# A recurrence and a sweep without 1 - z, and a one-hot matrix built on another engine

**Profile.** How to read it: one execution, slowest core, us unless ns; L and a number is a source line. 1 busy time by engine, 2 the same in 40 slices (tenths; PEclk the granted TensorE clock), 3 DMA queues, 4 the chain that set the end, 5 groups by cost and what they waited for, 6 DMA issues and landing times. The chain is left out here.

```text
span 330.1 us, 7973 instructions; the slowest of 8 cores (321.4 to 330.1 us)
## 1 busy us (share of the span) xinstructions
PE 273.9 (83%) x2065; PEld 256.7 (78%) x2065; DVE 215.3 (65%) x1046; ACT 208.8 (63%) x790; POOL 92.3 (28%) x210
## 2 busy tenths in 40 slices
PE   5069999999999999999999689929947948917955
PEld 4059998998899999999999589919947938917944
DVE  0159999999888998989998435614532523615384
ACT  1158998998899999999887355503621622412752
POOL 2125534446455453442423100000000000303261
PEclk9569999999999999999999779967995996976999
DMA  4469300212000000000000000000000000000002
GB/s 117 103 158 225 106 4 1 76 24 49 18 4 2 2 3 2 2 1 3 3 1 2 2 2 0 2 8 13 8 5 7 12 8 10 8 8 4 1 0 65
DMA packets 19443, 8.80 MB, mean 27 GB/s; under 512 B 4512, under 2 KB 19376, under 8 KB 19376
## 3 DMA queue, kind: packets, MB, share of 16 engines
q1 hardware_dynamic: 18000, 7.39, 9.2%
q10 hardware_dynamic: 1376, 0.66, 0.9%
HBM read 6.60 MB, written 1.05 MB: 23 GB/s over the span
## 5 line engine op out<-in xcount | busy, mean ns | idle before, releaser
L1085 PE MATMUL bank<-xa_s,w_t 128*128 128x128 f32 x384 | 68.3, 285 | 1.0 <-DVE pre_s L835 0.6
L1085 PEld LDWEIGHTS bank<-xa_s,w_t 128*128 128x128 f32 x384 | 57.1, 198 | 2.7 <-DVE pre_s L835 1.3
L477 POOL TENSOR_TENSOR zw_s<-z_s,w_s 128x128 f32<-128x128 f32 x64 | 29.2, 457 | 67.8 <-ACT z_s L571 67.6
L1085 PE MATMUL bank<-w_s,w_t 128*128 128x128 f32 x258 | 43.9, 293 | 0.0
L683 ACT ACTIVATE r<-bank 128x128 f32<-128x128 f32 x38 | 10.5, 277 | 44.7 <-PE bank L1085 44.7
L585 ACT ACTIVATE h_a<-x_res,rs_a 128x128 f32<-128x128 f32 x64 | 30.8, 483 | 9.5 <-DVE rs_a L802 9.5
L1085 PEld LDWEIGHTS bank<-w_s,w_t 128*128 128x128 f32 x258 | 33.7, 190 | 1.5 <-DVE w_s L849 0.2
L505 POOL TENSOR_TENSOR x_res<-x_res,h_own 128x256 f32<-128x256 f32 x4 | 3.1, 802 | 93.1 <-DMA h_own<-h_rows 93.1
L829 DVE SCALAR_TENSOR_TENSOR hn_s<-bank,bcol,r_s 128x128 f32<-128x128 f32 x64 | 22.3, 349 | 10.4 <-ACT r_s L562 5.9
L1120 PE MATMUL bank<-ident,score 128*128 128x128 f32 x64 | 17.9, 280 | 12.5 <-DVE junk L808 12.5
L787 DVE BATCH_NORM_STATS2 st_a<-x_res 128x6 f32<-128x128 f32 x64 | 18.4, 289 | 14.8 <-DMA x_res<-in_x_dram 14.8
(11 more groups left out here) (185 smaller groups left out, 786.3 us busy)
## 6 DMA issues: line engine op xcount, KB each, us to landing
x_res<-in_x_dram SPq DMA_DIRECT2D x15, 256.0 KB, 6.4
adj_s<-in_adj_dram SPq DMA_DIRECT2D x1, 512.0 KB, 15.9
adjn_scr<-low_s SPq DMA_DIRECT2D x1, 512.0 KB, 3.2
out_dram<-o_s SPq DMA_DIRECT2D x4, 128.0 KB, 1.8
h_own<-h_rows SPq DMA_DIRECT2D x24, 16.0 KB, 1.8
x_res<-in_x_dram SPq DMA_DIRECT2D x2, 128.0 KB, 7.9
w<-in_L_gnn_W_dram SPq DMA_DIRECT2D x2, 128.0 KB, 2.7
w_nat<-in_L_gnn_W_ih_dram ACTq DMA_DIRECT2D x1, 192.0 KB, 5.2
```

Of the source, the lines that this page charges most:

```text
L477: g_.tensor_tensor(zw_s[:, :], z_s[:, :], w_s[:, t % 2, :], ALU.mult).then_inc(zo_done, 1)
L1085: return mm(out_, l, r, start=start, stop=True, skip_group_check=True)
```

**Starting point.**

| what | value |
|---|---|
| time, median of 3 runs | 333.11 us |
| profiled execution, slowest core (core 2) | span 330.1 us |
| TensorE (matmul) busy | 273.9 us, 83% |
| VectorE busy | 215.3 us, 65% |
| ScalarE busy | 208.8 us, 63% |
| GpSimd busy | 92.3 us, 28% |
| GRU steps, starts of r at 77.58 and 79.95 us | 2.37 us apart |
| GRU steps, starts of r at 121.59 and 124.20 us | 2.61 us apart |
| 50 to 150 us: granted TensorE clock | 1.00 |
| 50 to 100 us: TensorE, VectorE, ScalarE, GpSimd busy | 49.3, 46.2, 44.6, 24.6 us |
| r of the sweeps (both lanes) | 38 instructions, so 19 sweeps |
| `pick` on VectorE | 64 instructions, median 342 ns |
| `omz_s` on ScalarE, 60 to 200 us | 50 instructions, mean 310 ns |
| `m_s` on VectorE | 64 instructions, 272, 278 and 420 ns (least, median, most) |

**Computes.**

```python
h = relu(layernorm(x))
# layer 0, one step per graph
score = x @ pool_p / norm(pool_p)
vals, idx = top_k(score, 128)
x_hat = x[idx] * tanh(vals)[:, None]
r = sigmoid(x_hat @ W_ir.T + b + W @ W_hr.T + b)
z = sigmoid(...)
n = tanh(x_hat @ W_in.T + b_in + r * (W @ W_hn.T + b_hn))
W = (1.0 - z) * n + z * W
out = A @ (x @ W)
# layer 1, node i, h is updated row by row
x_par = norm_adjT[:, i] @ h
r, z = sigmoid(...x..., ...x_par...)
hc = tanh(x @ W_coux.T + b_coux + x_par * r @ W_couh.T + b_couh)
h[i] = z * x_par + (1.0 - z) * hc
# layers 2 and 3 (a graph convolution with an MLP, one with a layer norm) are untouched
```

**Modification.** 1 - z is no longer computed on ScalarE. In the GRU, m_s now holds (z - 1) n, one VectorE instruction with a scalar and two tensors; the state is zw - m, and the r sum uses a negated copy of the weight, made once. In the sweeps, z1 is read in the same way, zx1 also gets a minus sign, the sums over links and the rows kept are negated, and the users subtract. `picks` moves from VectorE to GpSimd, behind `gate_z` and ahead of `rstd_b` and `rstd_a` in each round. The counts of the gates' semaphore go from 4 to 3 per sweep.

```diff
@@ GpSimd
+            def picks(t):
+                u = t % UN
+                pool.wait_ge(rk, t + 1)
+                pool.wait_ge(th_done, t + 1)
+                need(pool, xa_ps, t - UN + 1)
+                g_.tensor_scalar(pick[:, u, :], iota[:, :], cnt[:, u, :], th[:, u, :], ALU.is_equal, ALU.mult).then_inc(pick_done, 1)
...
-            pipeline(T, [(GRU, gate_z), (GRU + 5, own(rstd_b)),
+            pipeline(T, [(GRU, gate_z), (6, picks), (GRU + 5, own(rstd_b)),
...
-                g_.tensor_tensor(x_two(p), x_two(p), two(h_own, p), ALU.add).then_inc(s_x1h, 1)
+                g_.tensor_tensor(x_two(p), x_two(p), two(h_own, p), ALU.subtract).then_inc(s_x1h, 1)
@@ ScalarE
+                a.activation(whr_neg[:, :], w_t[:, W_HH, :], ACT.Copy, scale=-1.0).then_inc(s_neg, 1)
...
-                need(act, omz_done, t)
+                need(act, m_done, t)
...
-                act.wait_ge(z_done, t + 1)
-                need(act, m_done, t)
-                a.activation(omz_s[:, :], z_s[:, :], ACT.Copy, scale=-1.0, bias=1.0).then_inc(omz_done, 1)
...
-            def gate_omz(it, lane):
-                act.wait_ge(s_gate[lane], after(it + 1, Z_GATE))
-                need(act, s_state[lane], after(it, M))
-                a.activation(omz1[:, lane, :], z1[:, lane, :], ACT.Copy, scale=-1.0, bias=1.0).then_inc(s_gate[lane], 1)
...
                 gate_r(it, 1)
-                gate_omz(it, 0)
                 gate_z(it, 1)
                 candidate(it, 0)
-                gate_omz(it, 1)
@@ VectorE
-                v.tensor_scalar(pick[:, u, :], iota[:, :], cnt[:, u, :], th[:, u, :], ALU.is_equal, ALU.mult).then_inc(pick_done, 1)
...
-                v.tensor_tensor(m_s[:, :], omz_s[:, :], n_s[:, :], ALU.mult).then_inc(m_done, 1)
+                v.scalar_tensor_tensor(out=m_s[:, :], in0=z_s[:, :], scalar=1.0, in1=n_s[:, :], op0=ALU.subtract,
+                                       op1=ALU.mult).then_inc(m_done, 1)
...
-                v.tensor_tensor(w_s[:, (t + 1) % 2, :], m_s[:, :], zw_s[:, :], ALU.add).then_inc(w_ready, 1)
+                v.tensor_tensor(w_s[:, (t + 1) % 2, :], zw_s[:, :], m_s[:, :], ALU.subtract).then_inc(w_ready, 1)
...
-                    v.tensor_tensor(xp[:, lane, :], base[:, lane, :], bX[lane][:, 0:P], ALU.add).then_inc(s_state[lane], 1)
+                    v.tensor_tensor(xp[:, lane, :], base[:, lane, :], bX[lane][:, 0:P], ALU.subtract).then_inc(s_state[lane], 1)
...
-                v.tensor_tensor(zx1[:, lane, :], z1[:, lane, :], bX[lane][:, 0:P], ALU.mult).then_inc(s_state[lane], 1)
+                v.scalar_tensor_tensor(out=zx1[:, lane, :], in0=bX[lane][:, 0:P], scalar=-1.0, in1=z1[:, lane, :],
+                                       op0=ALU.mult, op1=ALU.mult).then_inc(s_state[lane], 1)
...
-                v.tensor_tensor(m1[:, lane, :], omz1[:, lane, :], hc1[:, lane, :], ALU.mult).then_inc(s_state[lane], 1)
+                v.scalar_tensor_tensor(out=m1[:, lane, :], in0=z1[:, lane, :], scalar=1.0, in1=hc1[:, lane, :],
+                                       op0=ALU.subtract, op1=ALU.mult).then_inc(s_state[lane], 1)
@@ TensorE
-                    add(bR[:, 0:P], w_t[:, W_HH, :], m_s[:, :]).then_inc(r_ps, 1)
+                    add(bR[:, 0:P], whr_neg[:, :], m_s[:, :]).then_inc(r_ps, 1)
```

More of the change, by code:

```diff
@@ L96, in graph_layers @@
         w_t = sb("w_t", [P, 13, P])
+        whr_neg = sb("whr_neg", [P, P])
         w1 = sb("w1", [P, 2, P])
@@ L150, in graph_layers @@
         hn_s, pre_s, zw_s = sb("hn_s", [P, P]), sb("pre_s", [P, P]), sb("zw_s", [P, P])
-        omz_s, m_s = sb("omz_s", [P, P]), sb("m_s", [P, P])
+        m_s = sb("m_s", [P, P])
         wn_s = sb("wn_s", [P, 2, P])
@@ L161, in graph_layers @@
         gate_in = sb("gate_in", [P, 2, LANES, 3, P])
-        xp, r1, rx, z1, omz1, hc1, zx1, m1 = (sb(n, [P, LANES, P]) for n in (
-            "xp", "r1", "rx", "z1", "omz1", "hc1", "zx1", "m1"))
+        xp, r1, rx, z1, hc1, zx1, m1 = (sb(n, [P, LANES, P]) for n in (
+            "xp", "r1", "rx", "z1", "hc1", "zx1", "m1"))
         h_rows = sb("h_rows", [P, LANES, NBK, P])
@@ L180, in graph_layers @@
         s_wt_ps, s_wt_sb = sem("w_turned"), sem("w_turned_copied")
+        s_neg = sem("negated_weights")
         s_setp, s_rb = sem("setup_vector_step"), sem("r_biases_ready")
@@ L201, in graph_layers @@
         hn_done, pre_done, zo_done = sem("hn_scaled"), sem("n_input_ready"), sem("zw_ready")
-        m_done, w_ready, omz_done = sem("omz_n_ready"), sem("w_ready"), sem("omz_ready")
+        m_done, w_ready = sem("n_part_ready"), sem("w_ready")
         wt_ps, wn_sb = sem("w_new_turned"), sem("w_new_copied")
@@ L216, in graph_layers, with after, gated @@
         s_sum, s_gate, s_state = lane_sems("sums_ready"), lane_sems("gates_ready"), lane_sems("states_ready")
-        R_SUM, Z_SUM, TURNED, C_SUM = R_GATE, Z_GATE, OMZ, CAND = XP, RX, ZX, M = 1, 2, 3, 4
-        def after(sweeps, result):
-            return 4 * (sweeps - 1) + result if sweeps > 0 else 0
+        R_SUM, Z_SUM, TURNED, C_SUM = XP, RX, ZX, M = 1, 2, 3, 4
+        R_GATE, Z_GATE, CAND = 1, 2, 3
+        def after(sweeps, result, steps=4):
+            return steps * (sweeps - 1) + result if sweeps > 0 else 0
+        def gated(sweeps, result):
+            return after(sweeps, result, 3)
         s_hown = sem("states_out")
@@ L314, in skipped @@
                 for s, steps in done:
-                    eng.wait_ge(s, m * SWEEPS + k - 1 if steps == 1 else after(m * SWEEPS + k, steps))
+                    eng.wait_ge(s, m * SWEEPS + k - 1 if steps == 1 else after(m * SWEEPS + k, steps, steps))
                     eng.sem_inc(s, (SWEEPS - k) * steps)
@@ L687, in gate_z @@
                 need(act, s_state[lane], after(it, ZX))
-                need(act, s_gate[lane], after(it, OMZ))
+                need(act, s_state[lane], after(it, M))
                 a.activation(z1[:, lane, :], bZC[lane][:, 0:P], ACT.Sigmoid).then_inc(s_gate[lane], 1)
-            def gate_omz(it, lane):
-                act.wait_ge(s_gate[lane], after(it + 1, Z_GATE))
-                need(act, s_state[lane], after(it, M))
-                a.activation(omz1[:, lane, :], z1[:, lane, :], ACT.Copy, scale=-1.0, bias=1.0).then_inc(s_gate[lane], 1)
             def candidate(it, lane):
@@ L839, in new_m @@
                 dve.wait_ge(n_done, t + 1)
-                dve.wait_ge(omz_done, t + 1)
+                dve.wait_ge(z_done, t + 1)
                 need(dve, r_ps, t + 1)
-                v.tensor_tensor(m_s[:, :], omz_s[:, :], n_s[:, :], ALU.mult).then_inc(m_done, 1)
+                v.scalar_tensor_tensor(out=m_s[:, :], in0=z_s[:, :], scalar=1.0, in1=n_s[:, :], op0=ALU.subtract,
+                                       op1=ALU.mult).then_inc(m_done, 1)
             def new_w(t):
@@ L939, in _ @@
                              (GRU, chain(new_m)), (1, chain(aggregate_a)), (GRU, chain(new_w)),
-                             (6, chain(picks)), (5, chain(score_a)),
+                             (5, chain(score_a)),
                              (GRU + 2, own(x1)), (GRU + 3, own(stats_b)), (GRU + 4, own(aggregate_b)),
@@ L950, in xp_sum @@
                 if k > 0:
-                    v.tensor_tensor(xp[:, lane, :], base[:, lane, :], bX[lane][:, 0:P], ALU.add).then_inc(s_state[lane], 1)
+                    v.tensor_tensor(xp[:, lane, :], base[:, lane, :], bX[lane][:, 0:P], ALU.subtract).then_inc(s_state[lane], 1)
                 elif m > 0:
-                    v.tensor_tensor(base[:, lane, :], xc_block(1, m, lane), far_cols(lane, m), ALU.add).then_inc(s_state[lane], 1)
+                    v.tensor_tensor(base[:, lane, :], xc_block(1, m, lane), far_cols(lane, m), ALU.subtract).then_inc(s_state[lane], 1)
                 else:
@@ L961, in times_gates @@
                 it = m * SWEEPS + k
-                dve.wait_ge(s_gate[lane], after(it + 1, R_GATE))
+                dve.wait_ge(s_gate[lane], gated(it + 1, R_GATE))
                 dve.wait_ge(s_state[lane], after(it + 1, XP))
                 v.tensor_tensor(rx[:, lane, :], r1[:, lane, :], (base if k == 0 else xp)[:, lane, :], ALU.mult).then_inc(s_state[lane], 1)
-                dve.wait_ge(s_gate[lane], after(it + 1, Z_GATE))
+                dve.wait_ge(s_gate[lane], gated(it + 1, Z_GATE))
                 dve.wait_ge(s_sum[lane], after(it + 1, TURNED))
@@ L968, in times_gates @@
                     need(dve, s_h[lane], m)
-                v.tensor_tensor(zx1[:, lane, :], z1[:, lane, :], bX[lane][:, 0:P], ALU.mult).then_inc(s_state[lane], 1)
+                v.scalar_tensor_tensor(out=zx1[:, lane, :], in0=bX[lane][:, 0:P], scalar=-1.0, in1=z1[:, lane, :],
+                                       op0=ALU.mult, op1=ALU.mult).then_inc(s_state[lane], 1)
             def kept_out(m, k, lane):
                 it = m * SWEEPS + k
-                dve.wait_ge(s_gate[lane], after(it + 1, CAND))
-                dve.wait_ge(s_gate[lane], after(it + 1, OMZ))
```

(18 more changed lines are left out.)

**After the run.** The edit cost 2.2% of the run time.

The changed kernel takes 341.68 us, the median of 4 runs (339.9 to 343.19), beside 333.28 us for the kernel before on the same chip: a ratio of 1.022, 95% interval 1.016 to 1.029. So it is slower, clear of the noise, and by more than my 335.0 us said; whether the loss is over 2% the interval leaves open. Medians here are over all executions of a kernel, while a ratio leaves out executions with one half of the chip at a lower clock or over 1.5% above the fastest, so it need not be the quotient of the medians. The profiled execution has a span of 341.0 us on core 3, which is now the slowest; before it was core 2 with 330.1 us.

The account below looks back on a forecast made before the run. The recurrence was taken as bound by its chain r, hn, pre, n, m, or by ScalarE's copies in 2.61 us steps. 333.1 + 3.6 + 0.5 + 0.3 - 1.9 = 335.6, taken as 335.0 us, range 331.2 to 338.5.

Parts of the forecast that it names:

- my 335.0 us: Whole kernel: forecast time after the change, slower than before; chance of slower 0.63.
- I expect about 0.12 us on some 30 chain-bound steps, 3.6 us.: Recurrence: the pick on GpSimd starts beside candidate product m and stretches it, 3.6 us in all.
- The m of 0.42 us: Recurrence, kernel before: m beside a one-input GpSimd pass took 0.42 us instead of 0.28, cited for the stretch.
- A pick of about 0.35 us also ends at the edge of the next GpSimd work ...: 0.5 us.: GpSimd queue: the pick ends just as work preparing the normalization every second step begins, costing 0.5 us.
- The edge: GpSimd queue in the recurrence: where a 0.35 us pick meets the next normalization work; priced at 0.5 us.
- Taking the subtraction off ScalarE and the pick off VectorE brings the recurrence nothing.: Recurrence: n starts when pre ends either way, and the pick precedes work with slack, so no gain.
- Over 19 sweeps that is 1.9 us.: Sweeps: without the subtraction z comes 0.16 us earlier, the candidate product about 0.10; gain 1.9 us.
- the scaled product zx, expected at 0.35 us: Sweeps: the scaled product lengthens from 0.29 to 0.35 us and uses up the rest of the gain.
- The negated weight copy, up to 0.3 us.: Start of the kernel: making the negated weight copy costs up to 0.3 us once.
- The range.: Whole kernel: forecast time between 331.2 and 338.5 us.
- The 331.5 us named for the other side: Whole kernel: the pick's pass misses m, leaving only the sweeps' gain, 331.5 us; chance of faster 0.26.

Follow-up runs that it names:

- the one with the eight forms run on GpSimd: Kernel before the change, plus eight forms of an elementwise instruction three times over on GpSimd behind the recurrence, results unread; sweeps 109.9 us, no whole time given.
- the one with spare picks where the other power follows: Changed kernel with the pick back on VectorE, plus an unread GpSimd pick every second graph, ahead of the normalization's power; 345.33 us, ratio 1.040.

**Why the prediction was wrong.**

The cause of the slowdown is one wait in VectorE's queue. The pick (the one-hot matrix) takes 0.91 us on GpSimd, so the power that GpSimd computes behind it, for the next graphs' normalization, ends late, in a step read from the trace 0.53 us after hn has started. VectorE's product of mean and rstd (the reciprocal deviation) waits for that power between hn and pre, on the recurrence's path, in every second step, and for finished graphs in every eighth. The time from hn to pre grows by 8.4 us over the 64 steps (mean of eight cores), which is all of the recurrence's growth from 159.1 to 167.4 us. With only those products moved behind the new state, the pick still at 0.90 us on GpSimd, the steps take 159.1 us again and the whole kernel 331.2 us, a ratio of 0.992 (0.986 to 0.998) to the kernel before. That is a balance: 1.8 us of the gain between hn and pre could have been had without the change, and m to the next r takes 1.6 us more than before it.

- **"I expect about 0.12 us on some 30 chain-bound steps, 3.6 us."** This step failed. The idea was that the pick on GpSimd would stretch m, which starts beside it. It does start beside it, within 0.03 us, yet m takes 0.30 us, not 0.40: on average 0.298 us in the changed kernel and 0.282 with the pick back on VectorE. That is about 1 us over the 64 steps, and in the changed kernel all gaps of the loop other than hn to pre together don't grow. The m of 0.42 us from which the 0.12 was taken is the only one of 64 in that trace above 0.30; two others that ran beside an instruction of the same kind took 0.274 and 0.277 us, having started 0.2 us behind it. One row was taken for a rule and carried over to an instruction of another form. The state's sum w is stretched more, 0.339 against 0.292 us, and the next r doesn't need it last. The Trainium skill, in "GPSIMD Engine Reference", Key points, says that GpSimd shares its SBUF interfaces with VectorE and contends with VectorE instructions of two SBUF inputs. The stretched m and w agree with that rule; it was not what set the time.

- **"A pick of about 0.35 us also ends at the edge of the next GpSimd work ...: 0.5 us."** This is the term that was mis-sized: the mechanism was the one that decided, and its price was 8.4 us, not 0.5. The prediction names no row for the 0.35 us; the nearest it shows is the 0.29 us of a one-input instruction on GpSimd that selects by position. The pick measured 0.91 us in the loop and 0.80 where GpSimd had no other work. Of that, the comparison makes 0.35 us (the same form with add takes 0.45) and the two scalars read from SBUF 0.16 (with constants 0.64). In the same page of the Trainium skill, in Engine selection, one-input work on GpSimd is called roughly line-rate. The measurements differ by form, from 0.30 us for add and multiply with constants to 0.80 us for the pick, and they decide. The edge was also passed before the change: in the even steps of the kernel before, hn to pre took 0.46 us, in the odd ones 0.38. So a later power went onto the path at once, and the powers of finished graphs, which the prediction didn't name, are caught as well. 32 useless picks added only where the other power follows cost 13.0 us, 32 added in the other rounds 3.6 us, 2.1 of it in the eighth steps.

- **Taking the subtraction off ScalarE and the pick off VectorE brings the recurrence nothing.** For the subtraction this is right. With the pick back on VectorE and 1 - z gone from ScalarE, the recurrence takes 159.3 us beside 159.1. ScalarE sheds 22 us of work, and that is off the path. No run takes the pick off VectorE without putting it on GpSimd, so that half isn't shown by itself.

- **"Over 19 sweeps that is 1.9 us."** The total came out, in part by luck. The stage takes 108.2 us beside 110.3, as a mean of the cores. Lane 1's z follows its r after 0.23 us, not 0.38, and the candidate product's weights load 0.10 us earlier, as forecast. But the sweep as a whole gets only about 0.06 us shorter at full clock, 1.1 us over 19. The rest goes with the granted TensorE clock of the stage, 0.858 against 0.837. A kernel with the subtraction (the one with the eight forms run on GpSimd) and one without it (the one with spare picks where the other power follows) both had 0.845, and took 109.9 and 109.3 us. Whether the change raised the clock is open. One part was off: the scaled product zx, expected at 0.35 us from its PSUM input, took 0.29. And on core 3, which sets the time now, the sweeps gained nothing.

- **The negated weight copy, up to 0.3 us.** The copy takes 0.29 us once. Whether it delays anything isn't resolved, as the first w starts anywhere from 21.8 to 26.9 us over the cores of the kernel before.

- **The range.** 331.2 to 338.5 us left out 341.68 because one GpSimd duration without a row of its own was taken as known. The edge had been seen; the pick at 0.8 us or more should have been the rival with the larger bound. The 331.5 us named for the other side also set the edge at nothing.

**What to carry to other kernels.**

Before work moves to an engine off the path, look at what stands behind it in that engine's queue and where the reader of that stands in its own. Here the reader waited at the worst place of VectorE's queue, between two links of the recurrence, and moving it behind the new state brought the recurrence back to its old length. Price an instruction on GpSimd from a row of the same form, comparison and scalar sources included; where there is none, carry a wide bound: here the pick took three times the nearest row, 0.91 against 0.29 us. A small instruction with a wait belongs behind a critical one, not ahead of it, if its result is read a round later; in this kernel that move would have been worth trying before the change too.

**What the runs showed of the hardware.**

- GpSimd's cost of one pass over 128x128 in float32 depends on the form: 0.30 us for add and multiply with constants, 0.45 with scalars from SBUF, 0.64 for is_equal and multiply with constants, 0.80 with scalars from SBUF, and 0.54 for a lone add. The last one, longer than the fused pair, I had not expected and can't explain.
- The same pick on VectorE takes 0.34 us, and 0.91 on GpSimd beside VectorE's work where it takes 0.80 with less of it around.
- Instructions on 2 columns can be stretched by far more than their size, and it depends on which engine starts first. With spare picks where the other power follows, VectorE's product of 128x2 took 0.40 to 0.45 us in the 16 steps in which GpSimd's zw had started 0.02 to 0.07 us before it, and 0.16 to 0.24 in the nine in which zw started behind it. In all of the 16 it ended 0.02 us behind the end of zw. GpSimd's add of 128x2 took 0.32 instead of 0.19 us beside VectorE's score product of two SBUF tensors, and 0.20 beside VectorE's pick, which reads one.
- VectorE's m, with two SBUF inputs, took 0.30 instead of 0.28 us when GpSimd's pick had started 0.01 us before it, and w 0.34 instead of 0.29 in the middle of the pick. So instructions of the two engines that overlap are not stretched alike, and a stretch has to be read from a row of the same pair.
- GpSimd's power of 128x2 takes 0.82 to 0.87 us in those steps of the kernel before in which it runs beside the score product, and 0.69 in those in which it doesn't; right behind the pick on GpSimd it comes later, no longer meets the score product, and takes 0.69 to 0.72 in 30 of 32 steps.
